# A gated cross-attention block: matmuls of 512 columns split into four, another fill, other stage orders

### Which function is being tuned?

```python
def bitlinear(x, w, b):                      # ternary weights, 8-bit activations
    xn = x * rsqrt(mean(x ** 2) + 1e-6)
    s = 127 / clip(max(abs(xn)), 1e-5)
    xq = clip(round(xn * s), -128, 127) / s
    t = 1 / clip(mean(abs(w)), 1e-5)
    wq = clip(round(w * t), -1, 1) / t
    return xq @ wq.T + b

def attention(q, k, v, mask):                # 16 heads of 8
    q, k, v = heads(q @ wq.T + bq), heads(k @ wk.T + bk), heads(v @ wv.T + bv)
    p = softmax(where(mask == 0, -1e9, q @ k.T / sqrt(8)))
    return merge(p @ v) @ wo.T + bo

x = x + tanh(g_xattn) * attention(layernorm(x), ctx, ctx, mask)
x = x + tanh(g_ffn) * bitlinear(gelu(bitlinear(layernorm(x), w1, b1)), w2, b2)
```

### What does the change do?

The first matmul of each hidden layer, its bias matmul and the bias matmul of the output projection are done per 128 columns instead of 512, each pair accumulated at once. In the fill, the sums of the weights and the ternary weights come earlier, the bias parts are made after chunk 0's maxima (`out_bias` and `bias_parts` are as before), their DMAs follow `spread_k(1)`, and `load_x(1)` is issued earlier. The order lists of all five engines are new; of those only TensorE's is shown whole.

```diff
@@ SyncE @@
+                if c == 1:                       (at the end of spread_k)
+                    out_bias_rows()
+                    bias_rows()
...
+            load_x(1)
             sp.wait_ge(mask_set, 16)
...
-            load_x(1)
...
-            out_bias_rows()
-            bias_rows()
@@ TensorE: project_out @@
-                nc.tensor.matmul(wo_ps, one_rows[:, 0:P], bo_rows[:, :], start=True, stop=False)
                 for j in range(PAIRS):
-                    last = nc.tensor.matmul(wo_ps[:, j * P:(j + 1) * P], attT[:, j * P:(j + 1) * P], woT[:, :],
-                                            start=False, stop=(j == PAIRS - 1))
+                    cols = slice(j * P, (j + 1) * P)
+                    nc.tensor.matmul(wo_ps[:, cols], one_rows[:, 0:P], bo_rows[:, cols], start=True, stop=False)
+                    last = nc.tensor.matmul(wo_ps[:, cols], attT[:, cols], woT[:, :], start=False, stop=True)
@@ TensorE: hidden @@
-                nc.tensor.matmul(to, xqT[:, j * P:(j + 1) * P], w1qT[:, :], start=True, stop=False)
                 rows = slice(j * BIAS_ROWS, (j + 1) * BIAS_ROWS)
-                nc.tensor.matmul(to, scale_pT[rows, :], b1_rows[rows, :], start=False, stop=True)\
-                  .then_inc(h_done, 1)
+                for n in range(HID // P):
+                    cols = slice(n * P, (n + 1) * P)
+                    nc.tensor.matmul(to[:, cols], xqT[:, j * P:(j + 1) * P], w1qT[:, cols], start=True, stop=False)
+                    last = nc.tensor.matmul(to[:, cols], scale_pT[rows, :], b1_rows[rows, cols], start=False, stop=True)
+                last.then_inc(h_done, 1)
@@ TensorE: fill and order @@
             project_q(0)
+            weight_sums()
+            project_v(0)
+            ternary_weights()
             pe.wait_ge(weights_ready, 6)
             nc.tensor.matmul(bias_ps, bv_cols[:, :], woT[:, :], start=True, stop=True).then_inc(bias_sum, 1)
-            project_v(0)
...
-                order = ((down, -3, 0), (scores, -1, 5), (scores, -1, 6), (hidden_T, -3, 1), (scores, -1, 7),
-                         (in_transposes, -2), (down, -3, 1), (values, -1, 2), (values, -1, 3), (hidden, -2, 0),
-                         (scores_max, 0, 0, 0), (scores_max, 0, 0, 1), (att_transposes, -1), (scores_max, 0, 1, 0),
-                         (hidden_T, -3, 2), (scores_max, 0, 1, 1), (hidden, -2, 1), (scores_max, 0, 2, 0),
-                         (scores_max, 0, 2, 1), (hidden, -2, 2), (scores_max, 0, 3, 0), (scores_max, 0, 3, 1),
-                         (project_out, -1), (hidden, -2, 3), (max_transposes, 0), (down, -3, 2), (x_transposes, 2),
-                         (hidden_T, -3, 3), (project_q, 2), (ctx_transposes, 2), (down, -3, 3), (scores, 0, 0),
-                         (scores, 0, 1), (project_k, 2), (project_v, 2), (scores, 0, 2), (hidden_T, -2, 0),
-                         (scores, 0, 3), (values, 0, 0), (scores, 0, 4), (values, 0, 1))
+                order = ((scores, 5, 7), (scores_max, 6, 1, 1), (hidden, 4, 0), (scores_max, 6, 2, 0),
+                         (scores_max, 6, 2, 1), (down, 3, 1), (scores_max, 6, 3, 0), (hidden, 4, 1),
+                         (scores_max, 6, 3, 1), (values, 5, 2), (values, 5, 3), (max_transposes, 6),
+                         (hidden_T, 3, 2), (hidden, 4, 2), (att_transposes, 5), (hidden, 4, 3), (down, 3, 2),
+                         (project_out, 5), (x_transposes, 8), (hidden_T, 3, 3), (scores, 6, 0), (scores, 6, 1),
+                         (project_q, 8), (ctx_transposes, 8), (down, 3, 3), (scores, 6, 2), (values, 6, 0),
+                         (scores, 6, 3), (project_k, 8), (scores, 6, 4), (values, 6, 1), (hidden_T, 4, 0),
+                         (project_v, 8), (scores, 6, 5), (in_transposes, 5), (down, 4, 0), (scores_max, 7, 0, 0),
+                         (scores_max, 7, 0, 1), (scores, 6, 6), (hidden_T, 4, 1), (scores_max, 7, 1, 0))
@@ VectorE: fill @@
+                if c == 0:                       (max_parts, as before)
                     value_ones()
+                    biases()
...
             moments(1)
+            dve.wait_ge(weights_in, 16 * SETUP_DMAS)
+            weight_sums()
+            shift(1)
+            ternary_weights()
             nc.vector.memset(k_s[1][:, :, :, :], 0.0).then_inc(k_zero, 1)
-            shift(1)
-            dve.wait_ge(weights_in, 16 * SETUP_DMAS)
-            out_bias()
-            bias_parts(slice(0, HID), 5)
-            dve.wait_ge(gates_ready, 1)
-            nc.vector.tensor_scalar(b2_b[:, :], b2_b[:, :], tanh_g[:, 1:2], None, ALU.mult).then_inc(weights_ready, 1)
-            ternary_weights()
```

More of the change, by code:

```diff
@@ L397, in spread_k @@
                                      k_p[c % 2][i * S:(i + 1) * S, part, :]).then_inc(done, 16)
+                if c == 1:
+                    out_bias_rows()
+                    bias_rows()
             def maxima(c):
@@ L439, in step @@
             def step(i):
-                order = ((spread_k, 5), (load_ctx, 7), (store, 1), (load_x, 9), (spread_q, 6), (keep_rows, 7),
-                         (mask_rows, 7), (maxima, 5))
+                order = ((store, -3), (load_ctx, 3), (keep_rows, 3), (mask_rows, 2), (spread_q, 2), (maxima, 1),
+                         (spread_k, 2), (load_x, 6))
                 for stage, ahead in order:
@@ L454, in _, with weight_sums, ternary_weights @@
             pe.wait_ge(ident_set, 2)
-            def ternary_weights():
+            def weight_sums():
                 pe.wait_ge(setup_w, 2)
                 nc.tensor.matmul(sum_ps, ones_f[:, :], w_abs[:, :], start=True, stop=True).then_inc(weight_sum, 1)
+            def ternary_weights():
                 pe.wait_ge(setup_w, 10)
@@ L463, in ternary_weights @@
                 last.then_inc(w1_T, 1)
-                pe.wait_ge(weights_ready, W_READY + 1)
+                pe.wait_ge(weights_ready, 7)
                 for n in range(4):
@@ L468, in ternary_weights @@
                 last.then_inc(w2_T, 1)
-                pe.wait_ge(weights_ready, W_READY + 2)
+                pe.wait_ge(weights_ready, 8)
             def scores_max(c, j, f):
@@ L548, in ctx_transposes @@
             def ctx_transposes(c):
-                if c == 1:
-                    ternary_weights()
                 after_slot(pe, ctx_in, c, 16)
@@ L765, in step @@
             def step(i):
[L766 to L771, removed]
+                order = ((squares, 4, 3), (x_out, 8), (hidden_T, 3, 3), (exponentials, 6, 0), (exponentials, 6, 1),
+                         (q_out, 8), (ctx_out, 8), (exponentials, 6, 2), (exponentials, 6, 3), (exponentials, 6, 4),
+                         (hidden_T, 4, 0), (exponentials, 6, 5), (in_out, 5), (v_out, 8), (exponentials, 6, 6),
+                         (hidden_T, 4, 1), (exponentials, 6, 7), (gelu, 5, 0), (squares, 5, 0), (gelu, 5, 1),
+                         (max_out, 7), (hidden_T, 4, 2), (att_out, 6), (gelu, 5, 2), (squares, 5, 1), (gelu, 5, 3),
+                         (squares, 5, 2))
                 for stage, ahead, *part in order:
@@ L890, in step @@
             def step(i):
-                order = ((normalise, 7), (base_out, 3), (root_norm, 8), (centre, 4), (root_hidden, 3),
-                         (root_token, 4), (hidden_integers, 3, 0), (hidden_integers, 3, 1), (token_integers, 4),
-                         (hidden_integers, 3, 2), (q_parts, 7), (hidden_integers, 3, 3), (k_parts, 7))
+                order = ((normalise, 2), (root_norm, 3), (centre, -1), (root_hidden, -2), (root_token, -1),
+                         (hidden_integers, -2, 0), (token_integers, -1), (hidden_integers, -2, 1), (q_parts, 2),
+                         (hidden_integers, -2, 2), (hidden_integers, -2, 3), (k_parts, 2), (base_out, -1))
                 for stage, ahead, *part in order:
@@ L957, in ternary_weights @@
                 nc.vector.tensor_copy(w2qT[:, :, :].rearrange("p t d -> p (t d)"), qT_ps).then_inc(weights_ready, 1)
+                dve.wait_ge(gates_ready, 1)
+                nc.vector.tensor_scalar(b2_b[:, :], b2_b[:, :], tanh_g[:, 1:2], None, ALU.mult).then_inc(weights_ready, 1)
                 nc.vector.tensor_scalar(w_inv[:, 0:1], w_inv[:, 0:1], TOKEN_G / 127, None, ALU.mult)\
@@ L963, in ternary_weights, with biases @@
                 dve.wait_ge(weights_ready, W_READY + 4)
+            def biases():
+                out_bias()
+                bias_parts(slice(0, HID), 5)
             def value_ones():
@@ L1160, in _ @@
             moments(1)
+            dve.wait_ge(weights_in, 16 * SETUP_DMAS)
+            weight_sums()
+            shift(1)
+            ternary_weights()
             nc.vector.memset(k_s[1][:, :, :, :], 0.0).then_inc(k_zero, 1)
-            shift(1)
-            dve.wait_ge(weights_in, 16 * SETUP_DMAS)
-            out_bias()
-            bias_parts(slice(0, HID), 5)
-            dve.wait_ge(gates_ready, 1)
```

(8 more changed lines are left out.)

### What did one profiled run look like?

One profiled execution on the slowest core, in us unless ns is written; L12 is line 12 of the kernel. 1 busy time (PEld: TensorE's weight loads), 2 busy tenths in 40 slices (PEclk: granted clock), 3 DMA queues, 4 the chain that ended last, 5 costly groups with the idle time before them and its releaser, 6 DMA issues.

```text
span 461.2 us, 17172 instructions
## 1 busy us (share of the span) xinstructions
PE 366.7 (80%) x6802; PEld 263.0 (57%) x6832; DVE 322.0 (70%) x1005; ACT 295.1 (64%) x559; POOL 311.9 (68%) x465
## 2 busy tenths in 40 slices
PE   3525686889898989897988989898889895968464
PEld 1313374657575757574665757575657573837232
DVE  5786527587978697975768686969685959394632
ACT  1211152757787878784777878787688786575662
POOL 4894582658787878786495969696968684334432
PEclk9999689989999999997899999999999999797855
DMA  5563773875678657578395956475747564300001
GB/s 153 133 111 81 105 150 61 106 94 112 96 103 126 136 95 126 107 103 116 51 144 82 135 99 148 84 148 75 136 68 127 79 110 58 61 6 26 21 3 45
DMA packets 60491, 44.06 MB, mean 96 GB/s; under 512 B 5900, under 2 KB 60156, under 8 KB 60412
## 3 DMA queue, kind: packets, MB, share of 16 engines
q1 hardware_dynamic: 59019, 42.05, 55.0%
q10 hardware_dynamic: 1392, 0.92, 0.6%
HBM read 12.49 MB, written 4.26 MB: 36 GB/s over the span
## 4 chain that ended last, share of the span: by engine, by line
PE 54%; DMA 13%; DVE 12%; issue 8%; ACT 7%; POOL 3%; SPq 2%; ACTq 0%; DVEq 0%; POOLq 0%
PE o_ps L518 14%; DMA q_s<-maxT 11%; PE t_ps L501 8%; DVE row_max L1009 7%; PE s_ps L484 6%; PE t_ps L590 4%; PE b_ps L564 3%; PE a_ps L571 3%; ACT probs L685 3%; PE y_ps L530 2%; PE a_ps L625 2%; PE y_ps L536 2%; PE a_ps L623 2%; ACT maxT L719 2%; PE b_ps L625 2%
## 5 line engine op out<-in xcount | busy, mean ns | idle before, releaser
L1009 DVE TENSOR_REDUCE row_max<-s_ps 128x8 f32<-128x512 f32 x128 | 81.3, 689 | 15.3 <-PE s_ps L484 15.0
L685 ACT ACTIVATE probs<-t_ps 128x512 f32<-128x512 f32 x128 | 72.6, 597 | 23.5 <-PE t_ps L501 22.8
L518 PE MATMUL o_ps<-v_w,probs 128*64 128x48 f32 x2048 | 72.3, 228 | 0.8 <-issue 0.8
L860 POOL TENSOR_SCALAR centred<-x,mv 128x128 f32<-128x128 f32 x64 | 22.9, 372 | 72.6 <-DVE mv L1050 72.6
L518 PEld LDWEIGHTS o_ps<-v_w,probs 128*64 128x64 f32 x2048 | 67.1, 143 | 2.5 <-issue 0.9
L501 PE MATMUL t_ps<-q_s,k_s 128*64 128x64 bf16 x2048 | 51.8, 200 | 13.9 <-DMA q_s<-maxT 6.5
L484 PE MATMUL s_ps<-k_s,q_s 122*64 122x128 bf16 x1024 | 50.0, 232 | 10.1 <-DVE row_max L1009 4.6
L501 PEld LDWEIGHTS t_ps<-q_s,k_s 128*64 128x64 bf16 x2048 | 42.4, 115 | 23.3 <-DMA q_s<-maxT 10.3
L1135 DVE SCALAR_TENSOR_TENSOR y_t<-y_ps,out_scale,x_b 128x128 f32<-128x128 f32 x62 | 21.6, 348 | 42.1 <-PE y_ps L536 41.2
L484 PEld LDWEIGHTS s_ps<-k_s,q_s 122*64 122x64 bf16 x1024 | 33.8, 114 | 30.0 <-DVE row_max L1009 17.4
L853 POOL TENSOR_SCALAR hq_f<-hid,hs 128x512 f32<-128x512 f32 x64 | 43.9, 689 | 9.1 <-PE y_ps L530 7.6
(11 more groups left out here) (148 smaller groups left out, 815.3 us busy)
## 6 DMA issues: line engine op xcount, KB each, us to landing
k_s<-k_p SPq DMA_DIRECT2D x192, 64.0 KB
q_s<-q_p SPq DMA_DIRECT2D x96, 128.0 KB, 4.8
ctx_t<-in_ctx SPq DMA_DIRECT2D x16, 256.0 KB, 4.7
x_t<-in_x SPq DMA_DIRECT2D x16, 256.0 KB, 4.8
out<-y_t SPq DMA_DIRECT2D x16, 256.0 KB, 4.9
keep<-mask_rows_d SPq DMA_DIRECT2D x16, 128.0 KB, 5.1
k_s<-mask_rows_d SPq DMA_DIRECT2D x16, 48.0 KB
q_s<-maxT SPq DMA_DIRECT2D x16, 48.0 KB
```

The costliest lines, as they stand in the source:

```text
L518: last = nc.tensor.matmul(o_ps[b * S:(b + 1) * S, at:at + VN], probs[j % 2][:, b, hp, :], v_w[c % V_SLOTS][:, first:first + VN], start=Tru ...
L685: nc.scalar.activation(probs[(u // 2) % 2][:, u % 2, :, :], t_ps[u % 2][:, :, :], ACT.Exp)\
L1009: nc.vector.tensor_reduce(row_max[:, j, :, heads].rearrange("p i n -> p n i"), s_ps[f][:, :, :, :], AX.X, ALU.max).then_inc(s_maxed, 1)
```

### How long did it take before?

| | of the profiled execution |
|---|---|
| time | 462.95 us |
| span of the records | 461.2 us |
| mean granted TensorE clock | 0.926 of full speed |
| TensorE (PE) busy | 366.7 us, 80% |
| TensorE weight loads (PEld) | 263.0 us, 57% |
| VectorE (DVE) busy | 322.0 us, 70% |
| GpSimd (POOL) busy | 311.9 us, 68% |
| ScalarE (ACT) busy | 295.1 us, 64% |

### Faster or slower?

Slower: a run takes 14.6% more time than it did.

The changed kernel takes 528.06 us (median of 11 runs) where the kernel before takes 463.4 us (10 runs). Some executions of either kernel fall in a slower state with a lower clock; without these the means are 526.1 and 459.1 us, a ratio of 1.146 with a 95% interval of 1.138 to 1.154: the change makes the kernel 15% slower.

The account below looks back on a forecast made before the run. The prediction took TensorE to set the pace through a loop of waits, 23.1 us per chunk with 20.8 busy. It summed 459 - 18 (orders) - 7 (fill) = 434 us, and predicted 435 us, range 422 to 455.

Parts of the forecast that it names:

- 18 us that the new orders would give in the steady steps: Middle of the kernel: the new TensorE order gives back 1.2 us in each of some 15 periods, 18 us.
- 7 us in the fill: Fill: with ternary weights first, the 3.47 us clear and bias work no longer precede TensorE's transposes; gain about 7 us.
- nothing for the split of the matmuls: Split matmuls: a 512-column matmul costs 0.32 us and four of 128 columns 0.33, so the split is worth nothing.
- the price of four small matmuls, 0.33 us: Chain of waits before the change: four 128-column matmuls, each with its own weights, cost 0.33 us against 0.32 for one.
- half of TensorE's waiting: Each chunk: TensorE waits some 2.3 us, of which about half, 1.2 us, was expected back.
- The transfer of the maxima is covered: Between the maxima's transposes and the scores: over 5 us of TensorE work lies under the 3.3 to 3.6 us transfer.
- the way that the prediction named for the time to end on the other side: New orders stall in-order engines on another, 15 x 0.8 = 12 us more: 464 us; slower by over 2% had chance 0.08.
- no clear of GpSimd, which was to limit the gain: Fill: GpSimd's own clears were to limit the gain to about 7 us.
- The drain: End of the kernel: its time was forecast to stay as before.

### Why was the prediction wrong?

It forecast 435 us, from 18 us that the new orders would give in the steady steps, 7 us in the fill, and nothing for the split of the matmuls. The kernel takes 528 us. The main cause is the split: in it stationary blocks (the weights that TensorE loads for a matmul) of 128 and of 32 rows alternate, and a small matmul then starts 0.16 us after the one before, where it could start after 0.06.

**The split was priced at nothing; it is nearly the whole loss.** With the new orders and fill but matmuls of 512 columns the kernel took 463.4 us, 1.4% above the kernel before (0.8 to 2.0%); with the old orders and the split alone, 539.1 us, 17.5% above. The failed step is the price of four small matmuls, 0.33 us, taken from the down projection. There, four matmuls of 128 columns follow each other with stationary blocks of one height, 128 rows; their starts lie 0.06 us apart (four of 0.22 us span 0.40), and only the last is followed by a block of another shape, 0.15 us later. In the split hidden layer a block of 128 rows and a bias block of 32 alternate, and each matmul starts 0.16 us after the one before: 1.28 us for a group instead of 0.64, four groups per chunk. With the bias matmuls stretched to 128 rows, and so with as many matmuls and loads but no change of height, the starts moved to 0.06 us apart and the kernel took 467.5 us. The cause is thus the alternation of heights, not the number of matmuls. The output projection, whose bias block has 3 rows, shows the same spacing, though no run put it back alone: a pair of 128 columns takes 0.58 us, four pairs 2.3 us, against 0.32 + 1.09 = 1.4 us before. In the changed kernel:

```profile
268.37 0.23 PE L591 MATMUL t_ps<-bo_rows,one_rows 3*128 3x128 bf16 x1
268.52 0.49 PE L592 MATMUL t_ps<-woT,attT 128*128 128x128 f32 x2
268.94 0.22 PE L591 MATMUL t_ps<-bo_rows,one_rows 3*128 3x128 bf16 x1
```

In the chain of waits of the kernel before:

```profile
312.12 0.32 PE t_ps L588
312.44 1.09 PE t_ps L590 x8
```

Together that is 4 x 0.64 + 0.9 = 3.5 us of TensorE time per chunk at full clock, of which 26.4 - 23.75 = 2.65 us show in the time from one chunk to the next. The trace of the kernel before gave the height of every stationary block; the row of 0.33 us was one with another kind of neighbour.

The Trainium skill states the rule: the page "TensorEngine Tiling (Array Packing)", under "Key Properties", says that changing the tiling mode, as from blocks of 128 rows to blocks of 32, drains TensorE. This case's traces agree, with 0.16 us against 0.06.

**The clock added to it.** The mean granted TensorE clock fell from 0.926 of full speed to 0.851. In the changed kernel it drops to half, 1.2 GHz, in the midst of alternating matmuls; here in the second of two groups of eight small matmuls of the hidden layer, with only the attention transposes between, the starts moving from 0.16 to 0.22 us apart:

```profile
154.53 0.23 PE L627 MATMUL a_ps<-w1qT,xqT 128*128 128x128 bf16 x1
154.69 0.22 PE L628 MATMUL a_ps<-b_rows,xqT 32*128 32x128 bf16 x1
154.85 0.29 PE L627 MATMUL a_ps<-w1qT,xqT 128*128 128x128 bf16 x1
155.07 0.28 PE L628 MATMUL a_ps<-b_rows,xqT 32*128 32x128 bf16 x1
```

From one transfer of the maxima to the next, one per chunk, the changed kernel needs 26.4 us at full clock and up to 30.5 us where it falls. Without the split the mean clock was 0.936, without the alternation in the hidden layer 0.930. The fifteen times from chunk to chunk lose 53.5 us to the split; of these, by an estimate, 40 us are the alternation at full clock, and the lower clock adds the other 14.

**The gain of the orders did not come.** Forecast were 1.2 us per chunk, half of TensorE's waiting. With 512-column matmuls the new orders need 23.75 us per chunk at full clock, against 23.1 before. The transfer of the maxima is covered, as forecast, but TensorE waits before it instead: for VectorE's parts of the maxima 14.4 us in all where the kernel before has 2.3 us of the kind, and for the exponentials 10.2 us where it was 4.1. The waits of TensorE, new orders and 512 columns (engine, its line, what it waited for, us in all, times, longest):

```profile
PE s_ps L598 <- DVE max_p L1035: 14.4, 12, 2.6
PE t_ps L504 <- ACT probs L688: 10.2, 14, 1.5
```

The new list of GpSimd puts long instructions beside VectorE's four small steps on that path, which take 1.69 us per chunk instead of 0.93. With GpSimd's addition of the second bias (1.27 us) replaced by a one-input copy (0.62 us), the time per chunk came down to 23.03 us and the kernel to 453.0 us, 1.3% below the kernel before (0.3 to 2.3%). The edit also takes work from GpSimd, and what that gave was not separated. So the way that the prediction named for the time to end on the other side, in-order engines stalling each other by half a microsecond to one more per chunk and 464 us, is about what the new orders and fill gave by themselves, 0.65 us and 463.4 us. The pair of engines was in part another: it named VectorE's reductions among ScalarE's exponentials, and VectorE's small steps beside GpSimd are what the runs showed; the longer wait for the exponentials, still 10.2 us with the copy, while that for the parts of the maxima fell to 6.5, was not tested.

The Trainium skill has this too: the page "SBUF — State Buffer", under "SBUF: two separate sides", says that VectorE instructions with two inputs in SBUF and GpSimd instructions that read SBUF lock each other out for a whole instruction. The traces agree for max_rest, one of the two-input steps among the four, which ends 0.08 us after GpSimd's addition, and 0.07 us after the copy.

**The fill came out at the forecast size.** Forecast were 7 us; the first transfer of the maxima is issued at 46.89 instead of 53.60 us. VectorE's clear of 3.47 us and the bias work did move behind the ternary weights, as the prediction said. But the clear, at 29.07 us now, stands in the chain of waits ahead of the first maxima instead, and no clear of GpSimd, which was to limit the gain, is in that chain; so the size is in part luck. **The drain did not stay**: after the last transfer the kernel needs 62.3 instead of 51.0 us. With 512 columns it needs 52.5, so most of it is the split again; the clock there is 0.65, against 0.73 with 512 columns.

### What carries over to other kernels?

Price a matmul by what stands next to it: the start-to-start distance in a row of equal stationary blocks says nothing of a sequence in which their heights alternate. When a wide matmul and its bias are cut into pieces, keep equal heights together, or leave the bias wide and first: with that the split group took the 0.64 us of the unsplit one again, though no run with a split came under the 463.4 us without it. Before an order list is changed, look which long instructions of GpSimd it puts beside VectorE steps that others wait for.

### What was not expected of the hardware?

- A change between stationary blocks of 128 and 32 rows costs about 0.10 us (0.16 against 0.06 us between starts at 128 columns). A change of shape without 32 rows, from 128\*128 to 122\*64, shows 0.15 us in the trace with equal heights in the hidden layer. The 512-column matmuls of the kernel before pay it as well: from the 0.06 us with equal heights, 512 columns are an estimated 4 x 0.06 = 0.24 us, and they take 0.32.
- A busy TensorE in the records does not keep the clock: from 376 to 388 us it is busy in every one of its 12 us at a granted clock of 0.50. Which activity the clock follows isn't shown by these runs.
- A 64-column step of VectorE that takes 0.23 us alone took 1.22 us beside a GpSimd addition of 1.27 us, and 0.57 us beside a GpSimd copy of 0.62 us.
